# PSUM banks in sigmoid attention: two for the scores and four for the weighted sums, in place of three and three

## What was changed

Six of the eight PSUM banks serve the two products of the attention. The score banks become two and the weighted-sum banks four. With the number of banks, the distance of each wait changes: a score group waits for the sigmoid two groups back in place of three, a weighted-sum group for the add four groups back in place of three. Nothing else is touched.

```diff
-            pqk = [AT.enter_context(nc.psum_tensor(f"pqk{i}", [128, 512], F32)) for i in range(3)]
-            pav = [AT.enter_context(nc.psum_tensor(f"pav{i}", [128, 512], F32)) for i in range(3)]
+            pqk = [AT.enter_context(nc.psum_tensor(f"pqk{i}", [128, 512], F32)) for i in range(2)]
+            pav = [AT.enter_context(nc.psum_tensor(f"pav{i}", [128, 512], F32)) for i in range(4)]
...
-                                              pav[n % 3][:, 0:128])
+                                              pav[n % 4][:, 0:128])
...
-                            i = E.tensor_tensor(dst, pav[n % 3][:, off:w], dst, OP.add)
+                            i = E.tensor_tensor(dst, pav[n % 4][:, off:w], dst, OP.add)
...
-                                     in_=pqk[n % 3][:, off:w], func=AF.Sigmoid,
+                                     in_=pqk[n % 2][:, off:w], func=AF.Sigmoid,
...
-                        if n >= 3:
-                            E.wait_ge(s_sig, n - 2)
+                        if n >= 2:
+                            E.wait_ge(s_sig, n - 1)
                         for dc in range(NDC):
                             i = E.matmul(
-                                pqk[n % 3][:, off:w],
+                                pqk[n % 2][:, off:w],
...
-                        if n >= 3:
-                            E.wait_ge(v_acc, n - 2)
+                        if n >= 4:
+                            E.wait_ge(v_acc, n - 3)
                         for t in range(8):
                             off = 16 * t if a == 0 else 0
                             i = E.matmul(
-                                pav[n % 3][:, off:w],
+                                pav[n % 4][:, off:w],
```

## The computation

```python
# x: [1, 16384, 4096], 4 heads of 1024, in float32
def layer(x):
    x = x + attn(layernorm(x))
    return x + ffn(layernorm(x))

def attn(x):                       # bind = mean|w| * sign(w), one vector per head
    xh = x.reshape(B, T, H, HD)
    Q, K, V = xh * q_bind, xh * k_bind, xh * v_bind
    scores = einsum('bthd,bshd->bhts', Q, K) * HD ** -0.5
    A = where(causal, sigmoid(scores * 4.0), 0.0)
    return einsum('bhts,bshd->bthd', A, V).reshape(B, T, D)

def ffn(x):                        # weight [4096, 4096], a rank-16 addition for part of the batch
    return einsum('bsd,od->bso', x, weight) + bias + low_rank(x)
```

## Where the time went without the edit

| | us |
|---|---|
| time, median of 3 runs | 5662.49 (5488.09 to 6102.48) |
| the profiled execution: time | 5492.03 |
| its span, slowest core | 5490.5 (cores 5463.3 to 5490.5) |
| TensorE busy, whole span | 4994.8 (91%) |
| VectorE busy | 2904.8 (53%) |
| ScalarE busy | 1544.5 (28%) |
| TensorE busy, 0 to 400 us / 400 to 800 / 800 to 1200 | 155.8 / 319.8 / 366.0 |
| TensorE busy, 1200 to 1600 us / 1600 to 2000 | 378.7 / 400.0 |
| granted clock of TensorE, mean of each core | 0.970 to 0.972 |

### One profiled run, no edit

How to read it: one execution, slowest core, us unless ns; L and a number is a source line. 1 busy time by engine, 2 the same in 40 slices (tenths; PEclk the granted TensorE clock), 3 DMA queues, 4 the chain that set the end, 5 groups by cost and what they waited for, 6 DMA issues and landing times.

```text
span 5490.5 us, 86315 instructions; the slowest of 8 cores (5463.3 to 5490.5 us)
## 1 busy us (share of the span) xinstructions
PE 4994.8 (91%) x29124; PEld 2699.3 (49%) x29124; DVE 2904.8 (53%) x5959; ACT 1544.5 (28%) x2263; POOL 478.9 (9%) x1609
## 2 busy tenths in 40 slices
PE   1467889999999999999999999999999959999999
PEld 1334444554565555556555554656555423444444
DVE  6777776654565443356444334654333436555554
ACT  2333333333343322234332222433222121111110
POOL 3333322221000000000000000000000000000000
PEclk9778999999999999999999999999999989999999
DMA  7776655442342211124321112522111243233331
GB/s 246 255 243 234 233 191 200 169 154 97 125 135 85 74 58 53 51 97 147 102 74 58 56 41 74 171 98 74 60 58 49 68 177 105 101 111 105 106 111 52
DMA packets 162023, 645.09 MB, mean 117 GB/s; under 512 B 19984, under 2 KB 19984, under 8 KB 155440
## 3 DMA queue, kind: packets, MB, share of 16 engines
q1 hardware_dynamic: 146192, 589.11, 31.8%
q0 software_dynamic: 15408, 50.48, 2.5%
HBM read 589.04 MB, written 50.46 MB: 116 GB/s over the span
## 4 chain that ended last, share of the span: by engine, by line
PE 80%; DVE 8%; DMA 4%; issue 3%; POOL 2%; ACT 1%; SPq 0%; DVEq 0%; POOLq 0%; ACTq 0%
PE pqk L704 29%; PE pav L723 29%; PE py L741 16%; PE ptk L686 4%; DMA ring<-xk 3%; DVE st L405 2%; DVE st L406 2%; ACT V L604 1%; DVE KT L451 1%; PE py L746 1%; DVE acc L496 1%; PE pu L762 1%; DVE x1o L429 1%; POOL gt L311 1%; DVE mv L411 0%
## 5 line engine op out<-in xcount | busy, mean ns | idle before, releaser
L723 PE MATMUL pav<-attn,V 128*128 128x384 bf16 (+11 forms) x10240 | 1949.8, 344 | 114.3 <-DVE acc L496 97.1
L704 PE MATMUL pqk<-QgT,KT 128*128 128x384 bf16 (+15 forms) x10240 | 1938.7, 342 | 7.5 <-DVE QgT L461 7.3
L723 PEld LDWEIGHTS pav<-attn,V 128*128 128x128 bf16 x10240 | 980.2, 100 | 876.0 <-issue 165.1
L704 PEld LDWEIGHTS pqk<-QgT,KT 128*128 128x128 bf16 x10240 | 975.5, 99 | 734.5 <-issue 25.3
L451 DVE CAST KT<-ptk 128x432 bf16<-128x432 f32 (+1 forms) x1152 | 626.0, 552 | 840.7 <-PE ptk L686 837.8
L631 ACT ACTIVATE attn<-pqk 128x384 bf16<-128x384 f32 (+14 forms) x1280 | 656.9, 514 | 1403.8 <-PE pqk L704 1397.8
L604 ACT ACTIVATE V<-ring,nmr,rc 128x1024 bf16<-128x1024 f32 x512 | 625.4, 1233 | 1336.4 <-PE pav L723 980.7
L496 DVE TENSOR_TENSOR acc<-pav,acc 128x384 f32<-128x384 f32 (+3 forms) x1248 | 696.3, 563 | 555.7 <-PE pav L723 553.9
L741 PE MATMUL py<-x1T,wb 128*128 128x512 bf16 x4096 | 907.5, 380 | 6.1 <-ACT wb L646 5.6
L686 PE MATMUL ptk<-ids_s,V 128*128 128x144 bf16 x4096 | 515.7, 233 | 275.7 <-ACT KT L620 224.8
L741 PEld LDWEIGHTS py<-x1T,wb 128*128 128x128 bf16 x4096 | 393.3, 98 | 482.9 <-issue 29.3
(11 more groups left out here) (80 smaller groups left out, 1101.2 us busy)
## 6 DMA issues: line engine op xcount, KB each, us to landing
ring<-xk SPq DMA_DIRECT2D x896, 512.0 KB, 5.0
wst<-wT SPq DMA_DIRECT2D x32, 2048.0 KB, 9.3
ring<-xq SPq DMA_DIRECT2D x64, 512.0 KB, 5.3
y<-yb POOLq DMA_DIRECT2D x128, 256.0 KB, 2.7
x<-x1o POOLq DMA_DIRECT2D x64, 256.0 KB, 5.8
x1T<-x SPq DMA_DIRECT2D x16, 1024.0 KB, 33.1
lA<-lAT SPq DMA_DIRECT2D x1, 768.0 KB, 7.0
lB<-lBT SPq DMA_DIRECT2D x1, 768.0 KB, 8.4
```

The lines of the kernel that those rows point to most:

```text
L704: i = E.matmul(pqk[n % 3][:, off:w], KT[f % 2][:, KW * (8 * b + dc):KW * (8 * b + dc) + 128], QgT3[:, dc, 128 * lo + off:128 * hi], start= ...
L723: i = E.matmul(pav[n % 3][:, off:w], V[f % 2][:, HD * t + 128 * b:HD * t + 128 * (b + 1)], attn[s % 2][:, 512 * t + off:512 * t + w], star ...
```

## On the chip

Change in run time: -1.0%.

| | before | after |
|---|---|---|
| lowest time, us | 5488.09 | 5430.06 |
| the profiled execution: time, us | 5492.03 | 5431.79 |
| its span, slowest core, us | 5490.5 | 5430.3 |
| TensorE busy, us | 4994.8 | 4975.1 |
| mean granted clock of TensorE, by core | 0.970 to 0.972 | 0.974 to 0.981 |

The changed kernel takes 0.9895 of the time before, 95% interval 0.9867 to 0.9924: about 57 us less. The median of its four runs is 5432.87 us, that of the kernel before 5576.6 us (four runs, one of them beside the changed kernel). In some executions of either kernel the cores of one die show a lower granted clock and the time is some per cent longer; ratios leave such executions out, and where only the other die of an execution is read, its cores are named.

What follows compares the result with a forecast made beforehand. The prediction took TensorE to bound the kernel where the change acts. About 17 us won at the weighted sums and 10 us lost at the scores gave -7 us on 5492 us: 5485 us, range 5440 to 5545.

Steps and rivals of the forecast that it cites:

- Which bank pays: Attention stage: the moved bank leaves the scores (7.5 us of waits, none on the sigmoid) for the weighted sums (97.1 on the add).
- How much of the avoided wait is kept: Weighted sums in head 0: a quarter kept, about 17 us; most of an avoided wait comes back at the next transposition.
- the prediction's picture of VectorE: Head 0: VectorE is busy with statistics and waits for loads, so most of an avoided wait comes back; no separate size.
- the sum: Whole kernel: -17 us at the weighted sums and +10 us at the scores give -7 us on 5492 us.
- The cost at the score banks: Narrow visits and head 0: sigmoids late behind a cast of V, some 50 places of about 0.2 us, 10 us.
- The strongest way to a slower end: Head 0: 78 held-back casts each stop TensorE one score group earlier, +118 us, 5610 us; slower by over 2% 0.05.
- the prediction's bound of 67 us: Weighted sums, first 1200 us: one further group, 1.52 us, over 44 waits wins at most 67 us.

## Afterwards

### Why the prediction was right in its direction and eight times too small

The prediction said that the kernel would get faster by 7 us, to 5485 us with a range of 5440 to 5545; it took about 57 us less (ratio 0.9895, interval 0.9867 to 0.9924), with a median of 5432.87 us, 7 us under the lower end of that range. It had called a change within 2% the likeliest, and that is what came.

**The main cause.** In head 0 VectorE computes the layer-norm statistics of a tile in one piece of 5.9 us, and during it no weighted-sum bank is read out. With three banks TensorE stood still for 84.9 us in 37 waits on the add in head 0, with four it stands for 42.4 us in 25 (core 3). Progress is read at the mask, which VectorE applies once in each of the 16 visits of a head: the 17 waits between the tenth mask and the sixteenth all began within such a piece. When the fourth group of reach was taken away in head 0 alone, the end of head 0 (VectorE's first write of `x1o`, mean of 8 cores) came at 1448.6 us in place of 1383.9, and the gain of the whole kernel was gone (ratio 0.9987, interval 0.9923 to 1.0051). When the statistics were cut to a quarter of the columns, which shortens the piece to 2.7 us, the change moved the end of head 0 by 5.9 us only, against 45.9 us with full statistics on the same four cores. That edit shortens VectorE's whole work on the statistics too; that it is the piece which holds TensorE is shown by where the 17 waits lie.

**Which bank pays: right.** The prediction read from the page that TensorE waited 97.1 us for the add and not at all for the sigmoid, and it concluded that the moved bank goes to where the waits are. With two score banks and still three for the weighted sums, nothing was gained: ratio 1.001, interval 0.9965 to 1.0054.

**How much of the avoided wait is kept: this step failed.** The prediction bounded the gain by 67 us (44 waits, one group of 1.52 us each) and then kept a quarter of it, 17 us, since VectorE was taken to be so busy in head 0 that most would come back at the next transposition. It did not come back. TensorE's waits for the transposed keys in head 0 were 224.8 us before and 216.5 us after (core 3). The page before shows TensorE's busy tenths in 40 slices, eight and above from the fifth slice to the end of head 0 in the eleventh, so most of head 0 is not bound as its first third is:

```profile
PE   1467889999999999999999999999999959999999
```

From the tenth mask to the sixteenth VectorE was busy for 362.57 of 591.09 us and TensorE for 545.28, so TensorE set the pace there, and what it waited less shortened the stretch: by 33.8 us in all with the busy time that fell. Up to the tenth mask the prediction's picture of VectorE holds (busy for 554.76 of 754.06 us, and 98.6 us of waits for loads), and still the mask came 20.5 us earlier, with 16.1 us less of waits on the add. Why nothing came back there was not tested by a run and stays open. The prediction also took head 0 to end a little after 1200 us; on core 3 its last mask is at 1345.15 us, and 84.9 us of waits on the add lie ahead of it, not the 77.3 us of the first 1200 us.

**The price of the clock: left out of the sum.** One wait of 2.67 us was followed by a granted clock down to 0.50 (1.2 GHz), in which 16 matmuls took 4.92 us in place of 3.24. From the tenth mask to the sixteenth this happened at nine of the 17 waits on the add before, and at none of the 14 after. The same 3070 instructions were busy there for 545.28 us before and 530.43 us after, while the clock went from 0.97 to 1.00: 14.9 of the 33.8 us. Up to the last mask of head 0 TensorE's busy time fell by 19.0 us (979.07 to 960.10 us, core 3), a third of the gain. The sum counted only the length of a wait.

**The cost at the score banks: the mechanism right, the sum close by luck.** The prediction put it at 10 us, from some 50 places of 0.2 us, where a sigmoid comes late behind a cast of V. The trace after shows 13.1 us of waits on the sigmoid in 10 waits of 1.3 us on average and 3.4 us at most (core 7). All ten stand behind a cast of V that had waited for the statistics, so the cause is the one named; but there are a fifth as many as forecast, each more than six times as dear, and none in the narrow visits outside head 0. With the two score banks alone head 0 ended 13.7 us later (1447.7 against 1434.0 us, mean of 8 cores). The strongest way to a slower end, one score group lost at each of 78 casts of V held back by the statistics (+118 us), did not happen: 10 waits in place of 78.

**How the terms add up.** By the end of head 0, mean of 8 cores: +13.7 us for the shorter reach of the scores and, by the rest, 1383.9 - 1447.7 = -63.8 us for the longer reach of the sums, -50.1 us in all. The mean span of the 8 cores fell by 58.1 us; the remaining 8 us come later (core 3: 59.6 - 54.3 = 5.3 us by the last mask) and were not taken apart. The -63.8 us come close to the prediction's bound of 67 us, but not by its terms. It gave each of 44 waits a group of 1.52 us. On core 3, up to the last mask of head 0, the waits on the add fell by 42.5 us and the busy time by 19.0 us, the waits on the keys by 8.3 us, while 12.9 us on the sigmoid were new; with 2.6 us of smaller changes the other way that is the 54.3 us.

### What to carry to other kernels

Look for the consumer that has other, long work in its queue, and take the longest such piece (here 5.9 us on VectorE) against the groups of the producer that it spans (here more than three of 1.5 to 1.9 us), not how busy the consumer is on average. With four banks waits of up to 2.1 us were left in the dense part of head 0. Whether an avoided wait is kept is decided stretch by stretch, and has to be read from the trace: where TensorE was busy nine tenths of the time and VectorE six tenths, all of it was kept, and here even the stretch in which VectorE was the busier of the two gave nothing back. A wait of TensorE can cost more than its length: the matmuls behind it belong into the sum.

### What the runs showed of the hardware

In the kernel before, one wait of 1.98 us left the next 16 matmuls at their usual 3.61 us and the granted clock at 1.00, while one of 2.67 us, in the same visit, was followed by a clock of 0.50 and by 4.92 us for 16 matmuls that otherwise took 3.24. So one further group of reach, 1.5 to 1.9 us, can save more than its own length: at that place the wait shrank by 1.54 us and the matmuls behind it by a further 1.68 us.

The length of the wait alone does not decide it. On core 3 the clock stayed at 1.00 behind another wait of 2.67 us, and on core 0 it fell behind a wait of 1.98 us and not behind one of 1.99 us:

```profile
876.02 2.42 PE L723 MATMUL pav<-attn,V 128*128 128x512 bf16 x8 [1.98 <-DVE acc L496]
...
877.30:880.60 3.30, 3.30 (x10) 1.27 (x9) 0.69 (x1) 0.40 (x1) 1.61 (x7) 0.50 0.25 101
...
969.79 1.89 PE L723 MATMUL pav<-attn,V 128*128 128x512 bf16 x8 [1.99 <-DVE acc L496]
...
969.80:973.80 4.00, 4.00 (x20) 1.87 (x21) 1.83 (x4) 0.40 (x1) 2.38 (x10) 1.00 0.21 86
```

What can be said from these runs is a share: from the tenth mask to the sixteenth on core 3, nine of twelve waits of 2.54 to 3.37 us were followed by 0.50, none of five of 1.86 to 1.99 us, and after the change none of 14 of up to 2.1 us.
